# Expert blocks' second weight matrices fetched by GpSimd through a table of row numbers

## The chip, the cores and the metric

The kernel runs on all 8 cores of one Trainium2 chip, one launch. The time is that of the slowest core, in microseconds (us). Before the change it is 532.73 us, the median of 3 runs (532.52 to 533.09). The profile shows core 4, the slowest.

## The reference, cut to what matters

```python
xn = layernorm(x)                                  # x: 4 x 2048 x 256
x + attention(xn) + moe(xn)

# attention: 16 heads of 64; 4 local heads look at neighbouring buckets,
# 12 heads attend to their own bucket and to a softmax mixture of buckets, then @ w_out + b_out

# moe: 64 routed experts (256 -> 64 -> 256, top 8 by the router) and 2 shared ones (256 -> 512 -> 256)
for W1, B1, W2, B2, e in experts:
    h = silu(xf @ W1 + B1) @ W2 + B2
    acc += where(ti == e, tw, 0).sum(-1)[:, None] * h
shared = sum_i silu(xf @ SW1[i] + SB1[i]) @ SW2[i] + SB2[i]
```

## The kernel before

Each core owns half of one batch's tokens, 1024 of them, and computes for them everything; no core talks to another. All products are float32, made of three passes: every operand is split into a high part (rounded to the format float32r) and a low part (what is left), and TensorE multiplies high by high, high by low and low by high (L556 to L558, a helper of all products).

First comes the attention, in eight pairs of heads (0 to 7), each with its weights in `wst`, split into `wh` and `wl` by GpSimd (L517, L519). Softmax rows are scaled by their inverse sums on GpSimd (`mul`, L536), turned by TensorE (`pt`, L681) and multiplied by the values (L696). The order of all this work is one list, `SCHEDULE`, which a function writes out by hand. Every engine walks the list and does the steps that it has a function for, so a step that is late on one engine holds all later steps on that engine.

Then come the expert blocks, 40 of them: 8 shared blocks (128 hidden columns each) and 32 routed blocks (two experts of 64 hidden columns each). Block k's weights are one row of 512 numbers for each of the 128 partitions: columns 0 to 255 the first matrix, 256 to 511 the second. They pass through four slots (`SLOTS`), block k in slot k % 4:

- SP loads `stage` (the tile `work`) with one transfer of 256 KB (`load_block`, L467). Blocks 0 to 3 wait for `cw_ready`; block k later waits for `block_split` k - 3, that is until block k - 4 has been split and its raw numbers aren't needed any more.
- ScalarE copies all 512 columns to the high part `ffn_h` (the tile `mixed_h`, step `w`, L932), after the load's semaphore and, from block 4 on, after the last product that reads the slot's old contents.
- GpSimd subtracts the high part and leaves the low part `ffn_l` (the tile `mixed_l`, L541), and counts `block_split`. TensorE's first product of the block waits for it.

The steps `w` of blocks 0 to 3 stand in the last pair's attention (blocks 0 and 1, then the split of that pair's output weights, then blocks 2 and 3), those of later blocks each behind the second product of the block four before. Between the attention and the experts' work stand the last pair's softmax steps.

A block is worked in two tiles of 512 tokens. Per tile TensorE makes the hidden values (`h`, six products), ScalarE applies silu (L941), VectorE multiplies by the routing weights in a routed block (`scale`, L1182, two operands in SBUF), ScalarE makes the high part (L952), VectorE the low part (L1188, two operands in SBUF), and TensorE adds the second matrix's products into PSUM (`y`, six products). `y` runs two tiles behind `h`. Once per routed block VectorE spreads the next block's routing weights over the partitions (`spread`, L1173).

Of the kernel before, what the change touches and what calls it, by code (L numbers as in the profile page):

```python
# [23 lines left out]
P = 128  # L24
# [4 lines left out]
B, T, D = 4, 2048, 256  # L29
H, LOCAL_H, DH, BUCKETS = 16, 4, 64, 64  # L30
W = T // BUCKETS
DC = D // P
# [5 lines left out]
PAIRS = H // 2  # L38
# [19 lines left out]
FTILES = OWN // FT  # L58
# [4 lines left out]
QKV = 3 * P  # L63
PAIR_W = DC * QKV + D
BLOCK_W = DC * P + D


C_IDENT, C_MASK, C_BOUT = 0, P, 4 * P
# [119 lines left out]
def program(nc, a, out):  # L188
    with ExitStack() as ctx:
        def sb(name, shape, dt=F32):  # L190
            return ctx.enter_context(nc.sbuf_tensor(name, shape, dt))

        def sem(name):
            return ctx.enter_context(nc.semaphore(name))
# [78 lines left out]
        logit, chosen, prob = (work[:, OWN + i * SUBS * E:OWN + (i + 1) * SUBS * E].rearrange("p (n e) -> p n e", e=E)  # L273
                               for i in range(3))
        stage = work[:, 0:SLOTS * BLOCK_W].rearrange("p (s k) -> p s k", s=SLOTS)
        top = sb("top", [P, SUBS, K_TOP])
        tsum = sb("tsum", [P, SUBS])
        tinv = sb("tinv", [P, SUBS])
# [14 lines left out]
        w_in = [sem(f"w_in{k}") for k in range(2)]  # L293
        sw_in = sem("sw_in")
        stage_in = [sem(f"stage_in{k}") for k in range(SLOTS)]
        consts_ready = sem("consts_ready")
        q_zeroed = sem("q_zeroed")
        sort_zeroed = sem("sort_zeroed")
# [132 lines left out]
        def _(sp):  # L431
# [29 lines left out]
            def load_block(k):  # L461
                if k >= SLOTS:
                    sp.wait_ge(block_split, k - SLOTS + 1)
                else:

                    sp.wait_ge(cw_ready, FTILES)
                sp.dma_start(stage[:, k % SLOTS, :], a["block_w"][k]).then_inc(stage_in[k % SLOTS], 16)  # L467

            load_x(0)
            load_x(1)  # L470
# [24 lines left out]
        @block.gpsimd  # L495
        def _(pool):
            def norm(k):

                if k < OWN_PARTS:
                    return  # L500
                pool.wait_ge(ln_step, LN_STEPS * (k + 1))
                for n in X_PARTS[k][1::2]:
                    nc.gpsimd.tensor_scalar(normed_tile(n), raw_tile(n), rstd[:, n:n + 1], shift[:, n:n + 1], ALU.mult, ALU.add
                                            ).then_inc(norm_odd_others, 1)

            def seed():

                pool.wait_ge(consts_in, 16)
                for k in range(OWN_PARTS):
                    pool.wait_ge(x_in[k], 16)  # L510
                nc.gpsimd.tensor_tensor(acc[:], xb[:, 0:OWN_TILES], bout.unsqueeze(1).to_broadcast([P, OWN_TILES, D]), ALU.add
                                        ).then_inc(seeded, 1)

            def split_columns(p, cols, hi, lo):

                if hi is not w_hi or p > 0:
                    nc.gpsimd.tensor_copy(wh[:, p % 2, cols], wst[:, p % 2, cols]).then_inc(hi, 1)  # L517
                pool.wait_ge(hi, p + 1)
                nc.gpsimd.tensor_tensor(wl[:, p % 2, cols], wst[:, p % 2, cols], wh[:, p % 2, cols].bitcast(F32), ALU.subtract  # L519
                                        ).then_inc(lo, 1)  # L520

            def splitw(p):
                pool.wait_ge(w_in[p % 2], 16 * (p // 2 + 1))
                if p >= 2:
                    wait_full(pool, *LAST_OF[p - 2])
                split_columns(p, slice(0, DC * QKV), w_hi, w_split)

            def splitwo(p):
                if p >= 2:
                    wait_full(pool, "op", p - 2, 3)  # L530
                split_columns(p, slice(DC * QKV, PAIR_W), wo_hi, wo_split)

            def mul(p, n):
                g = groups_of(p)
                pool.wait_ge(p_inv, nth["inv", p, n])
                nc.gpsimd.tensor_tensor(probs_of(p, n), probs_of(p, n), rinv[:, slot_of(p, n), 0:g].unsqueeze(2).to_broadcast(  # L536
                    [P, g, BANK // g]), ALU.mult).then_inc(p_done, 1)

            def w(k):
                pool.wait_ge(block_hi, k + 1)  # L540
                nc.gpsimd.tensor_tensor(ffn_l[:, k % SLOTS, :], stage[:, k % SLOTS, :], ffn_h[:, k % SLOTS, :].bitcast(F32),  # L541
                                        ALU.subtract).then_inc(block_split, 1)

            nc.gpsimd.memset(qz[:], 0.0)
            nc.gpsimd.memset(ptz[:], 0.0).then_inc(q_zeroed, 1)
            does = dict(norm=norm, seed=seed, splitw=splitw, splitwo=splitwo, mul=mul, w=w)
            for step in SCHEDULE:
                if step[0] in does:
                    does[step[0]](*step[1:])
# [265 lines left out]
        def _(act):  # L815
# [111 lines left out]
            def w(k):  # L927

                act.wait_ge(stage_in[k % SLOTS], 16 * (k // SLOTS + 1))
                if k >= SLOTS:  # L930
                    act.wait_ge(y_done, nth["y", k - SLOTS, FTILES - 1])
                nc.scalar.activation(ffn_h[:, k % SLOTS, :], stage[:, k % SLOTS, :], ACT.Copy).then_inc(block_hi, 1)  # L932
# [282 lines left out]
                    does[step[0]](*step[1:])  # L1215


INPUTS = dict(x=(T, D), consts=(P, C_ALL), pair_w=(PAIRS, P, PAIR_W), sort=(len(SINKS), P, 2 * BUCKETS), block_w=(BLOCKS, P, BLOCK_W))


def build_program():
# [68 lines left out]
```

## Time and profile before

| | |
|---|---|
| median of 3 runs | 532.73 us |
| span of the profiled execution (core 4) | 530.8 us; the other cores 529.5 to 530.6 |
| what lies around that span, against the median | 1.9 us |
| TensorE busy | 507.0 us, 96% |
| VectorE busy | 361.2 us, 68% |
| ScalarE busy | 284.3 us, 54% |
| GpSimd busy | 112.0 us, 21%, 102 instructions |
| 40 block loads on SP | 256 KB each, 2.6 us from issue to landing |

The profiled execution's own time is given by its span alone; what lies around it is taken as the difference to the median. Busy time is that of instructions that compute; the issue of a transfer is not counted in it. A row of a timeline shows when an instruction began, how long it took, and in brackets how long the engine had been idle before it and whose result ended that. In the chain and in the waits L numbers are lines of the kernel before. A TensorE product's end is modelled, so products overlap in the timeline; the distance between their starts is the measure.

### The profile page before, as it was taken

The page shows a single profiled execution, that of the slowest core. Times are in us where ns is not written, and L with a number is a line of the kernel's source. Part 1 is how long each engine was busy: PE and PEld are TensorE (multiplying, and loading weights), DVE is VectorE, ACT ScalarE, POOL GpSimd, SP SyncE. Part 2 cuts the span into 40 slices and gives each one's busy share as a digit, 9 for nine tenths or more (in the row PEclk, how much of TensorE's full clock was granted, in tenths as well). Part 3 has the DMA queues.
Part 4 walks back from the last instruction along what each step waited for, and adds up shares of the span by engine and source line. Part 5 has one row for each costly group of instructions (what it writes and reads, how often), then busy time and mean ns, then how long its engine had stood idle before and what let it go on. Part 6 is the DMA issues. An engine that isn't in the chain of part 4 may idle for free.

```text
span 530.8 us, 10988 instructions; the slowest of 8 cores (529.5 to 530.8 us)
## 1 busy us (share of the span) xinstructions
PE 507.0 (96%) x3554; PEld 432.9 (82%) x3554; DVE 361.2 (68%) x645; ACT 284.3 (54%) x512; POOL 112.0 (21%) x102
## 2 busy tenths in 40 slices
PE   4959989999999999999999999999999999999996
PEld 3857878988989999899899788888777777777774
DVE  4595677786776867857567232577777777777774
ACT  3616546456465574564667745554554554545552
POOL 4251315004031040030105202122112112122200
PEclk9969999999999999999999999999999999999999
DMA  8540060100101001200002001211111211211002
GB/s 221 150 80 0 11 77 2 46 2 1 47 2 47 2 1 46 82 1 1 1 4 80 18 23 41 59 41 40 61 40 41 60 41 40 60 41 41 0 2 79
DMA packets 14374, 21.66 MB, mean 41 GB/s; under 512 B 2800, under 2 KB 8048, under 8 KB 14320
## 3 DMA queue, kind: packets, MB, share of 16 engines
q1 hardware_dynamic: 14032, 20.38, 14.7%
q10 hardware_dynamic: 288, 0.59, 0.6%
q8 instruction: 31, 0.51, 0.4%
q14 instruction: 23, 0.19, 0.1%
HBM read 17.82 MB, written 1.05 MB: 36 GB/s over the span
## 4 chain that ended last, share of the span: by engine, by line
PE 62%; DVE 20%; issue 8%; ACT 7%; DMA 2%; DVEq 1%; ACTq 0%; POOL 0%; SPq 0%; POOLq 0%
PE ps L556 13%; PE ps L558 12%; PE ps L557 12%; PE ps L620 8%; DVE shared L1182 7%; PE ps L696 5%; DVE shared L1173 4%; ACT shared L941 2%; ACT mixed_h L932 2%; PE ps L648 2%; PE ps L673 2%; DVE wl L1188 2%; DMA xb<-in_x 2%; PE ps L681 1%; DVE pr L1056 1%
## 5 line engine op out<-in xcount | busy, mean ns | idle before, releaser
L952 ACT ACTIVATE wh<-shared 128x512 fp32r<-128x512 f32 x80 | 50.6, 633 | 96.5 <-DVE shared L1182 87.2
L1188 DVE TENSOR_TENSOR wl<-shared,wh 128x512 fp32r<-128x512 f32 x80 | 54.7, 684 | 61.8 <-ACT wh L952 61.8
L541 POOL TENSOR_TENSOR mixed_l<-work,mixed_h 128x512 fp32r<-128x512 f32 x40 | 51.9, 1300 | 187.9 <-ACT mixed_h L932 187.9
L1182 DVE TENSOR_TENSOR shared<-shared 128x512 f32<-128x512 f32 x64 | 60.3, 942 | 14.8 <-ACT shared L941 14.6
L556 PE MATMUL ps<-wh,mixed_h 128*128 128x512 f32 x160 | 64.5, 403 | 1.7 <-DVE wl L1188 1.5
L556 PE MATMUL ps<-xh,mixed_h 128*128 128x512 f32 x160 | 62.8, 393 | 0.0
L558 PE MATMUL ps<-wh,mixed_l 128*128 128x512 f32 x160 | 62.5, 391 | 0.0
L557 PE MATMUL ps<-wl,mixed_h 128*128 128x512 f32 x160 | 62.4, 390 | 0.0
L558 PE MATMUL ps<-xh,mixed_l 128*128 128x512 f32 x160 | 62.3, 390 | 0.0
L557 PE MATMUL ps<-xl,mixed_h 128*128 128x512 f32 x160 | 62.3, 389 | 0.0
L846 ACT ACTIVATE kv<-ps 64x256 f32<-64x256 f32 (+1 forms) x72 | 39.6, 621 | 38.9 <-PE ps L558 38.7
L941 ACT ACTIVATE shared<-ps,consts 128x512 f32<-128x512 f32 x80 | 54.0, 674 | 11.6 <-PE ps L558 10.2
L536 POOL TENSOR_TENSOR pr<-pr,rinv 128x512 f32<-128x512 f32 x20 | 20.8, 1042 | 181.3 <-DVE rinv L1067 181.3
L1008 DVE COPY kv<-ps 64x256 f32<-64x256 f32 (+1 forms) x72 | 44.8, 638 | 16.0 <-ACT kv L846 10.7
L620 PE MATMUL ps<-rt,rows_x 128*128 128x128 f32 x384 | 52.2, 286 | 0.0
L1023 DVE TENSOR_TENSOR mixed_l<-ps,mixed_h 128x512 fp32r<-128x512 f32 x48 | 32.4, 687 | 28.0 <-ACT mixed_h L875 27.9
L620 PEld LDWEIGHTS ps<-rt,rows_x 128*128 128x128 f32 x384 | 47.7, 196 | 1.2
L556 PEld LDWEIGHTS ps<-wh,mixed_h 128*128 128x128 f32 x160 | 30.0, 187 | 17.4 <-issue 12.1
L1173 DVE STREAM_SHUFFLE shared<-cwq 128x1024 f32<-128x1024 f32 x32 | 42.2, 1318 | 0.0
L556 PE MATMUL ps<-xh,wh 128*128 128x512 f32 x96 | 38.9, 405 | 0.0
L558 PE MATMUL ps<-xh,wl 128*128 128x512 f32 x96 | 37.6, 391 | 0.0
L557 PE MATMUL ps<-xl,wh 128*128 128x512 f32 x96 | 37.5, 390 | 0.0
(152 smaller groups left out, 1003.2 us busy)
## 6 DMA issues: line engine op xcount, KB each, us to landing
work<-in_block_w SPq DMA_DIRECT2D x40, 256.0 KB, 2.6
wst<-in_pair_w SPq DMA_DIRECT2D x7, 512.0 KB, 3.9
others<-in_x SPq DMA_DIRECT2D x2, 512.0 KB, 13.1
rows_x<-shared SPq DMA_DIRECT2D x8, 128.0 KB
rows_x<-others SPq DMA_DIRECT2D x8, 128.0 KB
out<-acc SPq DMA_DIRECT2D x4, 256.0 KB, 2.5
consts<-in_consts SPq DMA_DIRECT2D x1, 566.0 KB, 10.4
xb<-in_x SPq DMA_DIRECT2D x2, 256.0 KB, 5.7
```

The source lines that it names most:

```text
L541: nc.gpsimd.tensor_tensor(ffn_l[:, k % SLOTS, :], stage[:, k % SLOTS, :], ffn_h[:, k % SLOTS, :].bitcast(F32), ALU.subtract).then_inc(bloc ...
L556: pe.matmul(outp, ah, bh, start=start, stop=False)
L557: pe.matmul(outp, ah, bl, start=False, stop=False)
L558: return pe.matmul(outp, al, bh, start=False, stop=stop)
L620: last = pe.matmul(psum("mix", p, g, c)[:, j * P:(j + 1) * P], rows_x[:, GROUP * g + j, c::DC], rt[:].rearrange("p s r u -> p (s r u)"), s ...
L846: last = nc.scalar.activation(to, src, ACT.Copy)
L941: nc.scalar.activation(hid[:, n % 2, :], psum("h", k, t), ACT.Silu, bias=bias[:, k:k + 1]).then_inc(*free_of(("h", k, t)))
L952: nc.scalar.activation(gh[:, n % 2, :], hid[:, n % 2, :], ACT.Copy).then_inc(g_hi, 1)
L1008: last = nc.vector.tensor_copy(to, src)
L1173: nc.vector.stream_shuffle(cwb[:, r % 2, :], cwq[:], [r] * (E // 2)).then_inc(cwb_ready, 1)
L1182: nc.vector.tensor_tensor(src, src, cwb[:, r % 2, t * FT:(t + 1) * FT], ALU.mult).then_inc(hid_scaled, 1)
L1188: nc.vector.tensor_tensor(gw[:, n % 2, :], hid[:, n % 2, :], gh[:, n % 2, :].bitcast(F32), ALU.subtract).then_inc(g_ready, 1)
```

## The change

The second matrix of each block leaves the array `in_block_w` and becomes an array of its own, `in_block_w2`, with 40 x 128 rows of 256 numbers. SP's load of a block shrinks to the first 256 columns (128 KB). The other 256 columns are fetched by GpSimd with an indirect transfer: for each partition it reads a row number from column k of the table `row_of` (value 128 k + partition, written once with iota) and takes that row. Four transfers are issued ahead of GpSimd's work on block 0, once `cw_ready` holds; from then on the transfer for block k + 4 stands right behind the subtraction of block k, with a wait for that subtraction. ScalarE's copy waits for both transfers.

```diff
@@ program @@
+        row_of = sb("row_of", [P, BLOCKS], mybir.dt.int32)
...
+        second_in = [sem(f"second_in{k}") for k in range(SLOTS)]
+        rows_named = sem("rows_named")
@@ sync, load_block @@
-                sp.dma_start(stage[:, k % SLOTS, :], a["block_w"][k]).then_inc(stage_in[k % SLOTS], 16)
+                sp.dma_start(stage[:, k % SLOTS, 0:FIRST_W], a["block_w"][k]).then_inc(stage_in[k % SLOTS], 16)
@@ gpsimd @@
+            def fetch_second(k):
+
+                nc.gpsimd.indirect_dma_start(stage[:, k % SLOTS, FIRST_W:BLOCK_W], None, a["block_w2"],
+                                             bass.IndirectOffsetOnAxis(ap=row_of[:, k:k + 1], axis=0)
+                                             ).then_inc(second_in[k % SLOTS], 16)
+
             def w(k):
+                if k == 0:
+                    pool.wait_ge(cw_ready, FTILES)
+                    pool.wait_ge(rows_named, 1)
+                    for first in range(SLOTS):
+                        fetch_second(first)
                 pool.wait_ge(block_hi, k + 1)
                 nc.gpsimd.tensor_tensor(ffn_l[:, k % SLOTS, :], stage[:, k % SLOTS, :], ffn_h[:, k % SLOTS, :].bitcast(F32),
                                         ALU.subtract).then_inc(block_split, 1)
+                if k + SLOTS < BLOCKS:
+                    pool.wait_ge(block_split, k + 1)
+                    fetch_second(k + SLOTS)
...
             nc.gpsimd.memset(ptz[:], 0.0).then_inc(q_zeroed, 1)
+            nc.gpsimd.iota(row_of[:], pattern=[[P, BLOCKS]], base=0, channel_multiplier=1).then_inc(rows_named, 1)
@@ scalar, w @@
                 act.wait_ge(stage_in[k % SLOTS], 16 * (k // SLOTS + 1))
+                act.wait_ge(second_in[k % SLOTS], 16 * (k // SLOTS + 1))
```

On GpSimd, from the last softmax products of pair 6 to the expert blocks, this stands in a row before (`wl<-wst,wh` is the split of the last pair's output weights, `pr` its probabilities):

```order
L536 TENSOR_TENSOR pr<-pr,rinv 128x512 [waits p_inv] x2
L541 TENSOR_TENSOR mixed_l<-work,mixed_h 128x512 [waits block_hi] x2
L517 CAST wh<-wst 128x256 [waits bank_full3]
L519 TENSOR_TENSOR wl<-wst,wh 128x256 [waits wo_hi]
L541 TENSOR_TENSOR mixed_l<-work,mixed_h 128x512 [waits block_hi] x2
L536 TENSOR_TENSOR pr<-pr,rinv 128x512 [waits p_inv] x2
L541 TENSOR_TENSOR mixed_l<-work,mixed_h 128x512 [waits block_hi] x36
```

And this stands there now, up to the last softmax products (L545 is the indirect transfer, L556 the subtraction, L540 the softmax product):

```order
L545 DMA work<-in_block_w2,row_of 128x256 [waits cw_ready,rows_named]
L545 DMA work<-in_block_w2,row_of 128x256 x3
L556 TENSOR_TENSOR mixed_l<-work,mixed_h 128x512 [waits block_hi]
L545 DMA work<-in_block_w2,row_of 128x256 [waits block_split]
L556 TENSOR_TENSOR mixed_l<-work,mixed_h 128x512 [waits block_hi]
L545 DMA work<-in_block_w2,row_of 128x256 [waits block_split]
L521 CAST wh<-wst 128x256 [waits bank_full3]
L523 TENSOR_TENSOR wl<-wst,wh 128x256 [waits wo_hi]
L556 TENSOR_TENSOR mixed_l<-work,mixed_h 128x512 [waits block_hi]
L545 DMA work<-in_block_w2,row_of 128x256 [waits block_split]
L556 TENSOR_TENSOR mixed_l<-work,mixed_h 128x512 [waits block_hi]
L545 DMA work<-in_block_w2,row_of 128x256 [waits block_split]
```

Eight transfers stand now ahead of the softmax products, four of them between subtractions; behind them subtraction and transfer take turns up to block 35. On SP the loads keep their places, and only their width changes. Before:

```order
L467 DMA work<-in_block_w 128x512 [waits cw_ready] x4
L467 DMA work<-in_block_w 128x512 [waits block_split] x36
```

Now, with the same waits and half the columns:

```order
L471 DMA work<-in_block_w 128x256 [waits cw_ready] x4
L471 DMA work<-in_block_w 128x256 [waits block_split] x36
```

The other engines keep their instructions and their order.

## Rows read from the trace of the kernel before

**Rows 1.** The table by stretch: busy us and count per engine, TensorE clock, DMA.

```profile
core 4: us, PE busy (x) PEld busy (x) DVE busy (x) ACT busy (x) POOL busy (x), PEclk, DMA share, GB/s
...
346.00:486.00 140.00, 139.47 (x594) 109.75 (x593) 106.74 (x148) 71.77 (x123) 32.65 (x25) 1.00 0.16 46
```

**Rows 2.** GpSimd's timeline, last shared and routed blocks: start us, us, line, idle before.

```profile
335.51 1.30 POOL L541 TENSOR_TENSOR mixed_l<-work,mixed_h 128x512 fp32r<-128x512 f32 x1 [4.14 <-ACT mixed_h L932]
340.95 1.28 POOL L541 TENSOR_TENSOR mixed_l<-work,mixed_h 128x512 fp32r<-128x512 f32 x1 [4.14 <-ACT mixed_h L932]
...
403.88 1.29 POOL L541 TENSOR_TENSOR mixed_l<-work,mixed_h 128x512 fp32r<-128x512 f32 x1 [4.41 <-ACT mixed_h L932]
```

**Rows 3.** The chain that ended last, 398 to 412 us: start us, us, what.

```profile
403.12 0.62 ACT mixed_h L932
...
404.48 1.18 DVE shared L1182
405.66 0.90 DVE shared L1173
```

**Rows 4.** The waits, 346 to 512 us: who waited for whom, us, times, longest.

```profile
ACT wh L952 <- DVE shared L1182: 81.7, 59, 1.9
...
DVE shared L1182 <- ACT shared L941: 13.3, 28, 0.5
```

**Rows 5.** VectorE's timeline, one routed block.

```profile
403.31 0.69 DVE L1188 TENSOR_TENSOR wl<-shared,wh 128x512 fp32r<-128x512 f32 x1 [0.88 <-ACT wh L952]
404.48 1.24 DVE L1182 TENSOR_TENSOR shared<-shared 128x512 f32<-128x512 f32 x1 [0.47 <-ACT shared L941]
...
405.65 1.32 DVE L1173 STREAM_SHUFFLE shared<-cwq 128x1024 f32<-128x1024 f32 x1
406.87 0.68 DVE L1188 TENSOR_TENSOR wl<-shared,wh 128x512 fp32r<-128x512 f32 x1
```

**Rows 6.** TensorE's weight loads, timeline of the same block.

```profile
401.95 0.19 PEld L556 LDWEIGHTS ps<-wh,mixed_h 128*128 128x128 f32 x1 [0.39 <-issue]
```

**Rows 7.** GpSimd's timeline around the first four blocks.

```profile
261.27 1.04 POOL L536 TENSOR_TENSOR pr<-pr,rinv 128x512 f32<-128x512 f32 x1 [0.71 <-DVE rinv L1067]
281.31 2.55 POOL L541 TENSOR_TENSOR mixed_l<-work,mixed_h 128x512 fp32r<-128x512 f32 x2 [19.00 <-ACT mixed_h L932]
283.80 0.40 POOL L517 CAST wh<-wst 128x256 fp32r<-128x256 f32 x1
284.34 0.73 POOL L519 TENSOR_TENSOR wl<-wst,wh 128x256 fp32r<-128x256 f32 x1
285.90 2.52 POOL L541 TENSOR_TENSOR mixed_l<-work,mixed_h 128x512 fp32r<-128x512 f32 x2 [0.83 <-ACT mixed_h L932]
291.39 2.05 POOL L536 TENSOR_TENSOR pr<-pr,rinv 128x512 f32<-128x512 f32 x2 [2.97 <-DVE rinv L1067]
```

**Rows 8.** What touches the stage buffer: duration ns min/median/max; landing us.

```profile
L467 SPq DMA_DIRECT2D work<-in_block_w x40: 327/328/1048, 218.3 to 485.6; - x40
...
DMA to landing us min/median/max: 2.3/2.6/4.4
```

**Rows 9.** GpSimd's groups of instructions: busy us, mean ns.

```profile
L511 POOL TENSOR_TENSOR acc<-xb,consts 128x2048 f32<-128x2048 f32 x1 | 4.5, 4492 | 0.0
```

**Rows 10.** VectorE's timeline at the first expert products.

```profile
293.51 0.69 DVE L1188 TENSOR_TENSOR wl<-shared,wh 128x512 fp32r<-128x512 f32 x1 [1.37 <-ACT wh L952]
294.80 0.69 DVE L1188 TENSOR_TENSOR wl<-shared,wh 128x512 fp32r<-128x512 f32 x1 [0.60 <-ACT wh L952]
```

**Rows 11.** TensorE's timeline at the same place.

```profile
294.35 0.47 PE L556 MATMUL ps<-wh,mixed_h 128*128 128x512 f32 x1 [0.44 <-DVE wl L1188]
...
295.78 1.03 PE L681 MATMUL ps<-consts,pr 128*128 128x128 f32 x8
```

**Rows 12.** ScalarE's timeline: the high parts of blocks 0, 1 and 4.

```profile
280.53 1.15 ACT L932 ACTIVATE mixed_h<-work 128x512 fp32r<-128x512 f32 x2
...
301.17 0.62 ACT L932 ACTIVATE mixed_h<-work 128x512 fp32r<-128x512 f32 x1
```

More of the change, by code:

```diff
@@ L65 @@
 BLOCK_W = DC * P + D
+FIRST_W = DC * P
 C_IDENT, C_MASK, C_BOUT = 0, P, 4 * P
@@ L1215, in _ @@
                     does[step[0]](*step[1:])
-INPUTS = dict(x=(T, D), consts=(P, C_ALL), pair_w=(PAIRS, P, PAIR_W), sort=(len(SINKS), P, 2 * BUCKETS), block_w=(BLOCKS, P, BLOCK_W))
+INPUTS = dict(x=(T, D), consts=(P, C_ALL), pair_w=(PAIRS, P, PAIR_W), sort=(len(SINKS), P, 2 * BUCKETS), block_w=(BLOCKS, P, FIRST_W),
+              block_w2=(BLOCKS * P, D))
 def build_program():
@@ L1269 @@
     second = np.concatenate([sw2.reshape(SHARED_BLOCKS, P, D), w2.reshape(ROUTED_BLOCKS, P, D)])
-    block_w = np.concatenate([np.concatenate([s1, r1]), second], axis=2)
+    block_w = np.concatenate([s1, r1])
+    block_w2 = second.reshape(BLOCKS * P, D)
     biases = np.concatenate([sb1.reshape(SHARED_BLOCKS, P), b1.reshape(ROUTED_BLOCKS, P), sb2.reshape(ES * DC, P)]).T
@@ L1286 @@
             "in_sort": np.ascontiguousarray(sort.reshape(len(SINKS), P, 2 * BUCKETS)),
-            "in_block_w": np.ascontiguousarray(block_w)})
+            "in_block_w": np.ascontiguousarray(block_w),
+            "in_block_w2": np.ascontiguousarray(block_w2)})
     r = run_bass_kernel_spmd(build_program(), maps, core_ids=list(range(CORES)))
```

## Prediction

> **What bounds the kernel now.** I read the table by stretch first, then GpSimd's timeline, the chain of waits, and VectorE's timeline. The expert blocks take most of what follows 288 us. In the table by stretch TensorE looks full from 346 to 486 us, 139.47 of 140 us [rows 1]. The reader should not stop there. GpSimd's subtraction L541 comes once per expert block, so the distance between two of them is the block's period. In the last shared blocks that is 340.95 - 335.51 = 5.44 us. In the routed blocks it is 4.41 idle + 1.29 busy = 5.70 us [rows 2]. Both kinds have the same 24 products, so a routed block loses about 0.27 us somewhere. The weight load at 401.95 shows where: 0.39 us in which TensorE has nothing to load, once per block [rows 6].
>
> The chain of waits says what holds it. It runs over ScalarE's copy L932, the scaling L1182 and the shuffle L1173 on VectorE [rows 3], and over no product. The waits agree: ScalarE's L952 waits 81.7 us for VectorE's L1182, in 59 waits, and L1182 13.3 us for ScalarE [rows 4]. So routed blocks turn on a loop of ScalarE and VectorE, with TensorE just behind. VectorE's timeline shows what lengthens the loop. The L1182 at 404.48 takes 1.24 us where its undisturbed sisters take about 0.69, as L1188 of the same size does [rows 5]. It ends at 405.72, and GpSimd's L541 at 403.88 ends at 405.17 [rows 2]: 0.55 us later, about what an unhindered one has left of its 0.69. Both read two operands from SBUF. VectorE waited for GpSimd. (Trainium skill, SBUF — State Buffer, "Who interferes with whom": a VectorE instruction with two SBUF inputs is locked out while a GpSimd instruction that reads SBUF runs. The trace agrees.)
>
> This gives two places where GpSimd matters. One is after each L541 in a routed block, where VectorE's next two-input instruction is L1188 at 406.87 [rows 5]. The other is the row of GpSimd's work from 281 to 293 us, with two softmax products at its end [rows 7].
>
> **The change, part by part.** Write D for the time that one indirect transfer keeps GpSimd. The trace has none on that engine, so D is bounded from the rows. Below: a 256 KB transfer takes SP's sequencer 0.327 us [rows 8]. Above: the longest GpSimd instruction, 4.49 us [rows 9]. GpSimd must form 128 row addresses, which is far more like its 128-partition work on one block (1.29 us, rows 2) than like either end. I take D = 1.3, and keep both ends.
>
> (Trainium skill, DMA: Bandwidth & Descriptors, "Latency and other measured facts": the first byte of a GpSimd transfer comes after about 1 us, of an SP one after about 0.6. No run here shows it yet. Read as an estimate of D it would be 1.0, and the sum below would come out within 0.1 us.)
>
> 1. SP's 40 loads become half as large. They take 2.6 us to land [rows 8] and are issued right after the subtraction of four blocks earlier. No one waits for them: worth 0.
>
> 2. The table of row numbers is one small instruction behind the two memsets, ahead of a stretch in which GpSimd waits for weights: 0.
>
> 3. The first four transfers. GpSimd ends its softmax products at 261.27 + 1.04 = 262.31 and is idle until 281.31 [rows 7], 19.0 us. Four transfers take 4 x 1.3 = 5.2 us there, at the upper end 18.0, and still fit. The copy of block 0 begins at 280.53 [rows 12] and needs only the first: 0.
>
> 4. Transfers 4 to 7 stand between the subtractions of blocks 0 to 3, and ahead of the two softmax products L536. These begin at 291.39, last 2.05, and end at 293.44 [rows 7]. Without waits GpSimd's work from 281.31 is 2.55 + 2.52 (four subtractions) + 1.27 (copy and subtraction from 283.80 to 285.07) + 2.05 = 8.39 us. Each transfer first waits for the subtraction before it to be complete, 0.14 us, as between the copy that ends at 284.20 and L519 at 284.34. So L536 ends at 281.31 + 8.39 + 4 x (D + 0.14) = 290.26 + 4D. For D = 1.3 that is 295.46. TensorE turns these results at 295.78 [rows 11]: just in time. But L536 now starts at 293.41, and VectorE's L1188 has two SBUF inputs and starts at 293.51 [rows 10]. It has to wait until the first L536 ends, 294.4, and perhaps the second, 295.5. TensorE's product at 294.35 waits for it [rows 11]. Cost: 0.9 us for one L536, 1.9 for both; if D is under 0.8 nothing meets and it is 0. From D = 1.4 on, the turned results themselves are late: 290.26 + 4D - 295.8, which is 2.5 us for D = 2.0. TensorE has no spare here, and what it loses is lost. I take 0.8.
>
> 5. From block 8 on one transfer per block. GpSimd is idle 4.41 us between two subtractions [rows 2], so it has room for D + 0.14 up to D = 4.2. The transfer for block k + 4 is issued right after the subtraction of block k, and ScalarE copies the slot 4 x 5.70 us after its last copy. That leaves (403.12 + 22.8) - 405.3 = 20 us [rows 3] for forming and landing: 0 for the data. Whether forming the addresses also shuts VectorE out is the open price. A two-input instruction on VectorE needs the way that GpSimd's reads use. The transfer reads 128 numbers and writes descriptors. I take it that it doesn't hold the read way for its length: 0. The other case is rival C.
>
> 6. ScalarE gets one more wait per block, for a transfer that landed about 15 us earlier: under 0.02 us each in its sequencer, and L932 is on the chain. 40 of them are at most 0.8 us; I take 0.1, since the waits in the chain overlap the instruction before.
>
> Sum: 0.8 + 0.1 = 0.9 us, of which I drop the tenth as finer than the parts are known. The profiled execution's span is 530.8 us, and the median of the timed runs 532.73, 1.9 us more for what lies around it. 530.8 + 0.8 + 1.9 = 533.5 us. A median moves by 0.2% at 1.07 us; below that I count it as no change. 533.5 lies within.
>
> **The rivals.**
>
> B, D is long, but keeps no one out. Then step 4 decides: the softmax products end at 290.26 + 4D. D = 2.0 gives +2.5, D = 2.5 gives +4.5: 535 to 537. It needs D above 1.6 to leave the band. For it: every row needs a number read and two addresses made. Against it: a GpSimd instruction over 512 columns and two inputs takes only 1.29.
>
> C, the transfer holds VectorE's second read way, the side of slower. In a routed block: L541 ends at 405.17, L1182 runs until 405.72, the transfer would take the way then and keep it until 405.72 + D. L1188 wants to start at 406.87 [rows 5]. The price is D - 1.15 in the loop that sets the period, and below D = 1.15 nothing. Transfers follow the subtractions of blocks 0 to 35 (the last load of before is issued at 485.6, rows 8). The subtraction at 340.95 [rows 2] is block 10's, so 26 of them, blocks 10 to 35, fall beside scaled blocks. D = 1.3 gives 26 x 0.15 = 4, D = 1.5 gives 9, D = 2.0 gives 22 us: with step 4's 0.8 to 2.5 that is 537, 543, 557. For it: L541 does shut L1182 out, in 29 of the 32 routed blocks (one of them in rows 5). Against it: an instruction that reads one number per partition has no cause to read throughout. (Trainium skill, SBUF — State Buffer, same section: the lock is kept for the whole instruction, but descriptor generation needs the write side, which tensor_tensor leaves free; the latter is called inferred. The first half makes C, the second my forecast. No row here settles it.)
>
> D', the transfer is longer than 4.2 us. Then GpSimd is the pace, 1.29 + 0.14 + D > 5.70, and step 4 alone gives over 11 us: above 545. Against it: the longest GpSimd row is a four times larger instruction.
>
> E, faster. If the transfer pushes the next L541 behind L1182, VectorE isn't held for 0.55 and the period falls to TensorE's 5.44: up to 26 x 0.26 = 6.8 us. That takes GpSimd busy past 409.6, so D over 4.2, and step 4 then costs more than is won. Only an unforeseen shift makes it faster. Equally the change could do less than it says only if the loads were on the path, and they aren't.
>
> **How the numbers follow.** My case (D about 1.3 or less, nothing held) 0.42. B 0.25, C 0.25, D' 0.03, E 0.05. B and C are slower by over 0.2% nearly throughout; small ones of both fall within, and a long meeting in step 4 leaves my case. Slower 0.54, same 0.41, faster 0.05. My case's own range is 532.5 to 534.6. The whole range reaches over B to C with D = 1.5: 532.4 to 543.0. It leaves out long holds and D', about 0.15, and faster, 0.05.
>
> **What would show it.** Per step: four transfers on GpSimd soon after 262 us; the softmax products L536 (now L540) late by 1 to 2 us, and the L1188 of 293.51 lengthened or late; the distance of two subtractions in routed blocks still 5.70 us and L1188 after the shuffle still 0.68 us. A longer distance with a lengthened or late L1188 is C. The same distance and a larger gap before 295.78 is B. ScalarE waiting for a transfer in the copy of a block, or GpSimd with less than 1 us idle per block, would make steps 5 and 1 wrong. A shorter distance would be E, and my account of the loop's slack would be wrong.

## The result and the profile after

The changed kernel takes 534.49 us against 532.68 us for the kernel before. The ratio of the runs is 1.0036, with a 95% interval of 1.0022 to 1.005, so the change costs about 1.8 us (1.2 to 2.7 by the interval). In some executions the cores of one die (cores 0 to 3 or 4 to 7) show a lower granted clock and the time is some per cent longer, here in one of five (561.23 us); all medians and ratios from here on leave these out. The profiled execution took 534.48 us, with spans of 530.2 to 532.8 us; the slowest is now core 6. Two lines of its page, the first of part 1 and one of part 5 (out<-in, count, busy us, mean ns, idle before):

```profile
PE 508.1 (95%) x3554; PEld 432.9 (81%) x3554; DVE 363.6 (68%) x645; ACT 284.4 (53%) x512; POOL 151.4 (28%) x143
...
L545 POOL DMA_INDIRECT work<-in_block_w,row_of x40 | 39.1, 977 | 28.9 <-POOL mixed_l L556 27.9
```

GpSimd's busy time grew by 39 us and the kernel's time by 1.8, so nearly all of it lies beside other work. One transfer keeps GpSimd 0.98 us. What it costs shows only in where the other engines' work stands. Four stretches, measured on GpSimd's timeline, cut the run so that each holds one step of the prediction:

| stretch (us) | before, 8 cores | after, cores 0-3 | after, cores 4-7 |
|---|---|---|---|
| F: first softmax product of pair 5 to that of pair 6 | 34.94 | 34.95 | 34.94 |
| A: second softmax product of pair 6 to the first subtraction; now with four transfers in it | 20.04 | 20.05 | 20.76, 21.54, 20.70, 20.87 |
| B: first subtraction to the fifth; now with four transfers in it | 20.62 to 20.65 | 21.65 to 21.67 | 21.66 to 21.69 |
| C: fifth to the fortieth | 205.10 to 205.17 | 205.19 to 205.26 | 205.21 to 205.32 |

So B lost 1.03 us on every core, A lost 0.66 to 1.5 us on the four cores of one die and nothing on the others, and C 0.1 to 0.2 us. Since the slowest core sets the time, A and B add up: 1.0 + 0.7 to 1.5 + 0.1, less what differs between the cores' beginnings.

GpSimd's timeline of core 6 in stretches A and B (start us, us, line, idle before), to be read against [rows 7]:

```profile
262.62 1.15 POOL L545 DMA_INDIRECT work<-in_block_w,row_of  x1 [0.17 <-issue]
264.08 0.95 POOL L545 DMA_INDIRECT work<-in_block_w,row_of  x1 [0.30 <-issue]
...
282.11 1.29 POOL L556 TENSOR_TENSOR mixed_l<-work,mixed_h 128x512 fp32r<-128x512 f32 x1 [14.59 <-ACT mixed_h L952]
284.17 0.96 POOL L545 DMA_INDIRECT work<-in_block_w,row_of  x1 [0.77 <-POOL mixed_l L556]
285.15 1.28 POOL L556 TENSOR_TENSOR mixed_l<-work,mixed_h 128x512 fp32r<-128x512 f32 x1
...
294.54 1.29 POOL L545 DMA_INDIRECT work<-in_block_w,row_of  x1 [0.77 <-POOL mixed_l L556]
295.85 2.05 POOL L540 TENSOR_TENSOR pr<-pr,rinv 128x512 f32<-128x512 f32 x2
```

Two numbers matter in it. The instruction is short, 0.96 us, but it begins 0.77 us after the subtraction that it waits for. Together they put 285.15 - 282.11 - 1.28 = 1.76 us between two subtractions. The softmax products begin 13.74 us after the first subtraction in place of 10.08. TensorE then waits for them, where it did not before [rows 11]:

```profile
295.14 0.47 PE L575 MATMUL ps<-wh,mixed_h 128*128 128x512 f32 x1 [0.45 <-DVE wl L1208]
...
297.05 0.63 PE L700 MATMUL ps<-consts,pr 128*128 128x128 f32 x4 [0.29 <-POOL pr L540]
298.05 0.63 PE L700 MATMUL ps<-consts,pr 128*128 128x128 f32 x4 [0.37 <-POOL pr L540]
298.43 0.48 PE L575 MATMUL ps<-xh,mixed_h 128*128 128x512 f32 x1
```

The product behind the turned probabilities starts 3.29 us after the product at 295.14. Before, it was 296.57 against 294.35 [rows 11], 2.22 us:

```profile
296.57 0.48 PE L556 MATMUL ps<-xh,mixed_h 128*128 128x512 f32 x1
```

The difference, 1.07 us, is the loss of stretch B. VectorE's timeline of the same core shows that its subtraction of two SBUF operands met the softmax products as well, but the second one (294.80 in rows 10) and not the first:

```profile
294.30 0.69 DVE L1208 TENSOR_TENSOR wl<-shared,wh 128x512 fp32r<-128x512 f32 x1 [1.37 <-ACT wh L972]
295.60 2.86 DVE L1208 TENSOR_TENSOR wl<-shared,wh 128x512 fp32r<-128x512 f32 x1 [0.61 <-ACT wh L972]
```

The second takes 2.86 us in place of 0.69, although it begins 0.25 us before the first softmax product, and it ends 0.56 us after the last of them. This costs nothing: TensorE's next products on `wh` and `wl` stand behind those of the next tile, start at 300.83 and don't wait.

What A lost is in ScalarE's timeline, core 6 first, then core 5 of the same execution. "remote" stands there for a wait that nothing in this core's profile ends:

```profile
266.68 0.60 ACT L894 ACTIVATE mixed_h<-ps 128x512 fp32r<-128x512 f32 x1
268.45 0.66 ACT L932 ACTIVATE aoh<-ps 128x256 fp32r<-128x256 f32 x2 [1.17 <-remote]
```

```profile
266.72 0.66 ACT L932 ACTIVATE aoh<-ps 128x256 fp32r<-128x256 f32 x2 [1.47 <-remote]
```

TensorE has a gap of 0.49 us ahead of 268.31 on core 6, inside a run of equal products. ScalarE's stop ends about 6 us after the first of the four transfers begins, on cores 4 to 7 and on none of cores 0 to 3.

### The profile page after: what moved, and what is told of

Read it like the earlier page. It is cut to its first block, busy times and chain, and to the rows that moved or that the text cites. A ratio compares the mean times of both kernels' runs of the same rounds, so it can differ in the third digit from the quotient of the medians.

```text
span 532.8 us, 11107 instructions; the slowest of 8 cores (530.2 to 532.8 us)
## 1 busy us (share of the span) xinstructions
PE 508.1 (95%) x3554; PEld 432.9 (81%) x3554; DVE 363.6 (68%) x645; ACT 284.4 (53%) x512; POOL 151.4 (28%) x143
## 2 busy tenths in 40 slices
DMA packets 16294, 21.67 MB, mean 41 GB/s; under 512 B 3440, under 2 KB 13808, under 8 KB 16240
## 4 chain that ended last, share of the span: by engine, by line
PE 60%; DVE 19%; issue 8%; ACT 6%; POOL 3%; DMA 2%; DVEq 1%; ACTq 1%; SPq 0%; POOLq 0%
PE ps L575 13%; PE ps L577 12%; PE ps L576 12%; PE ps L639 8%; DVE shared L1202 8%; PE ps L715 5%; DVE shared L1193 4%; ACT shared L961 2%; ACT mixed_h L952 2%; PE ps L667 2%; PE ps L692 2%; DMA xb<-in_x 2%; DVE wl L1208 1%; PE ps L700 1%; PE ps L682 1%
## 5 line engine op out<-in xcount | busy, mean ns | idle before, releaser
L1208 DVE TENSOR_TENSOR wl<-shared,wh 128x512 fp32r<-128x512 f32 x80 | 56.8, 711 | 60.8 <-ACT wh L972 60.8
L556 POOL TENSOR_TENSOR mixed_l<-work,mixed_h 128x512 fp32r<-128x512 f32 x40 | 52.1, 1303 | 124.5 <-ACT mixed_h L952 124.5
L540 POOL TENSOR_TENSOR pr<-pr,rinv 128x512 f32<-128x512 f32 x20 | 20.8, 1043 | 178.4 <-DVE rinv L1087 178.4
L545 POOL DMA_INDIRECT work<-in_block_w,row_of x40 | 39.1, 977 | 28.9 <-POOL mixed_l L556 27.9
```

Of the source, the lines that this page charges most:

```text
L1208: nc.vector.tensor_tensor(gw[:, n % 2, :], hid[:, n % 2, :], gh[:, n % 2, :].bitcast(F32), ALU.subtract).then_inc(g_ready, 1)
```

## The experiments

All are timed in turns with the kernel before, whose median was 532.75, 532.26 and 532.41 us in the three sets of runs. The first and the third set ran on one chip, the second on another. The stretches below are those of the table above.

### Transfers 4 to 7 behind the softmax products

```diff
-                if k + SLOTS < BLOCKS:
+                if SLOTS <= k + SLOTS < BLOCKS and k >= SLOTS:
                     pool.wait_ge(block_split, k + 1)
                     fetch_second(k + SLOTS)
@@ mul, behind the product @@
+                if (p, n) == (PAIRS - 1, 1):
+                    pool.wait_ge(block_split, SLOTS)
+                    for k in range(SLOTS, 2 * SLOTS):
+                        fetch_second(k)
```

> The changed kernel, but the transfers for blocks 4 to 7 are issued behind the last pair's two softmax products instead of between the subtractions of blocks 0 to 3. Theory (step 4 costs: the products come late because transfers and their waits stand ahead of them): from the first subtraction to the fifth it takes 20.6 us as in the kernel before, not 21.66, and the time is 1.0 us below the changed kernel's, about 533.4. Rival (the loss in this stretch comes from the transfers as such, wherever they stand): 21.6 us again, and no gain.

Measured: 533.39 us, ratio 1.001 (1.0 to 1.0019), 1.1 us below the changed kernel. B is 20.62 to 20.65 us on all cores, to the hundredth that of the kernel before. A is still 20.65 to 21.50 us on cores 4 to 7. So all of B's loss came from transfers standing ahead of the softmax products, and the rest of the change's cost is elsewhere.

### Plain transfers from GpSimd

```diff
-                nc.gpsimd.indirect_dma_start(stage[:, k % SLOTS, FIRST_W:BLOCK_W], None, a["block_w2"],
-                                             bass.IndirectOffsetOnAxis(ap=row_of[:, k:k + 1], axis=0)
-                                             ).then_inc(second_in[k % SLOTS], 16)
+                nc.gpsimd.dma_start(stage[:, k % SLOTS, FIRST_W:BLOCK_W], a["block_w2"][k * P:(k + 1) * P, :]
+                                    ).then_inc(second_in[k % SLOTS], 16)
```

> The changed kernel with plain transfers from GpSimd in place of the indirect ones, at the same places. Theory (the queue and its issue cost, not the row numbers): one transfer keeps GpSimd about 1.0 us as the indirect one's 0.96, the stretch of the first four blocks is again 21.5 to 21.7 us, and the time 534.5 within 0.5. Rival (reading the row numbers costs): the transfer is shorter by 0.3 us or more, so the stretch shrinks by up to 4 x 0.3 = 1.0 us and the time falls to 533.5.

Measured: 533.86 us, ratio 1.0017 (1.0008 to 1.0026). The rival's side: the plain transfer is shorter, and stretch B is 21.27 to 21.29 us. A is 20.04 or 20.05 us on all cores: no stop of ScalarE anywhere. GpSimd, VectorE and TensorE of core 5:

```profile
280.92 1.29 POOL L555 TENSOR_TENSOR mixed_l<-work,mixed_h 128x512 fp32r<-128x512 f32 x1 [16.74 <-ACT mixed_h L951]
282.77 0.55 POOL L545 DMA_DIRECT2D work<-in_block_w  x1 [0.56 <-POOL mixed_l L555]
...
291.85 2.05 POOL L540 TENSOR_TENSOR pr<-pr,rinv 128x512 f32<-128x512 f32 x2
```

```profile
293.12 1.35 DVE L1207 TENSOR_TENSOR wl<-shared,wh 128x512 fp32r<-128x512 f32 x1 [1.37 <-ACT wh L971]
```

```profile
294.61 0.47 PE L574 MATMUL ps<-wh,mixed_h 128*128 128x512 f32 x1 [1.11 <-DVE wl L1207]
```

Here the softmax products are in time for TensorE (they end at 293.90). But they now run while VectorE's subtraction of two SBUF operands (L1188 of the kernel before) becomes ready, at 293.12. It takes 1.35 us in place of 0.69, and TensorE's wait for that grows from 0.44 [rows 11] to 1.11 us. This is the meeting that step 4 described, by itself. (Trainium skill, SBUF — State Buffer, "Who interferes with whom": such a VectorE instruction is shut out while a GpSimd instruction reads SBUF. The trace agrees: 0.67 us more.)

### SP loads both parts

```diff
                 sp.dma_start(stage[:, k % SLOTS, 0:FIRST_W], a["block_w"][k]).then_inc(stage_in[k % SLOTS], 16)
+                sp.dma_start(stage[:, k % SLOTS, FIRST_W:BLOCK_W], a["block_w2"][k * P:(k + 1) * P, :]
+                             ).then_inc(second_in[k % SLOTS], 16)
```

GpSimd's `fetch_second` calls are gone.

> The arrays are split as in the changed kernel, but SP loads both parts with a plain transfer each and GpSimd issues none (it still writes the table). Theory (all cost is in what GpSimd issues): the time of the kernel before, 532.7, within 0.2%, and no wait of ScalarE at 267 us. Rival (the second wait of ScalarE per block, or the 1 KB rows, cost something): 40 x 0.02 = 0.8 us more, or a longer period than 5.70 us in the routed blocks.

Measured: 533.05 us, ratio 1.0006 (0.9996 to 1.0015). A 20.04, B 20.62 to 20.64, C 205.09 to 205.24 us, no stop. Twice as many transfers, half as long rows and ScalarE's second wait together can't be told from nothing.

### The first four transfers 30 us earlier

```diff
@@ splitw @@
                 split_columns(p, slice(0, DC * QKV), w_hi, w_split)
+                if p == PAIRS - 1:
+                    pool.wait_ge(cw_ready, FTILES)
+                    pool.wait_ge(rows_named, 1)
+                    for first in range(SLOTS):
+                        fetch_second(first)
```

The same lines are gone from `w`.

> The changed kernel, but the first four transfers are issued at about 231 us, behind the last weight split, where GpSimd is idle for 28 us. In the changed kernel cores 4 to 7 lose 0.7 to 1.5 us around 267 us, in a wait of ScalarE of 1.2 to 1.5 us that nothing in the profile ends, just after these four transfers. Theory 1 (the four transfers' traffic or first use causes it): the wait moves with them to 231 to 240 us or goes, and the stretch from the last softmax product of pair 6 to the first subtraction is 20.05 us on all cores. Theory 2 (it belongs to the place in the program, for example to the fetch of instructions there): the wait stays at 267 us on some cores. If it goes for good, the time falls by 0.7 to 1.2 us.

Measured: 535.51 us, ratio 1.0047 (1.0034 to 1.006). A is 20.04 us on all cores. F, which holds the transfers now, is 34.95 us on cores 0 to 3 and 35.68, 35.87, 35.95 and 36.73 us on cores 4 to 7. One line of the waits of core 7, the slowest (us in total, times, longest):

```profile
ACT kv L865 <- remote: 3.2, 1, 3.2
```

Cores 5 and 6 have such a wait of 0.6 us, and core 4 none that is named, though TensorE stops there too. So the stop goes with the transfers, not with the place in the program; moving them made it no smaller.

### One indirect transfer at the very start

```diff
             nc.gpsimd.iota(row_of[:], pattern=[[P, BLOCKS]], base=0, channel_multiplier=1).then_inc(rows_named, 1)
+            pool.wait_ge(rows_named, 1)
+            nc.gpsimd.indirect_dma_start(tried[:], None, a["block_w2"],
+                                         bass.IndirectOffsetOnAxis(ap=row_of[:, 0:1], axis=0)).then_inc(tried_in, 16)
```

The first of the four transfers waits in addition until this one has landed, which it did long before.

> The changed kernel with one more indirect transfer, into a spare tile, right behind the table of row numbers at about 5 us, where GpSimd waits for weights. The earlier runs: on cores 4 to 7 ScalarE stops for 1 to 3 us some microseconds after the first four indirect transfers, wherever these stand, and not with plain transfers from GpSimd. Theory 1 (the first indirect transfer of a run causes it, once): it moves to the first 15 us and the stretch from the last softmax product of pair 6 to the first subtraction is 20.05 us on all cores. Since that time lies beside the loads of x, up to 1 us is won. Theory 2 (four indirect transfers close together cause it): nothing at the start, and cores 4 to 7 again show 20.7 to 21.5 us.

Measured: 534.28 us, ratio 1.0036 (1.0023 to 1.005). The single transfer runs at 5.60 us for 1.11 us, and no wait of this kind follows it. A is 20.68, 21.42, 20.64 and 21.48 us on four cores and 20.04 on the other four. So it isn't the first transfer of a run. The four cores are 0 to 3 this time. In the second set of runs it was cores 0 to 3 in all three kernels with four indirect transfers in a row, in the first set cores 4 to 7 in both, and in the profile of the changed kernel cores 4 to 7. The two sets ran on different chips, so as far as this is on record each chip has its one die that stops.

Nor does the loading of instructions end the stop. ScalarE of core 3 goes on at 267.18 us in this run, and from 253 to 268.2 us that core's DMA engines move nothing but the four transfers' packets; its next block of instructions is read at 268.26.

### The first four transfers apart

```diff
@@ splitw, behind the split of the last pair's weights @@
...
+                    for first in range(SLOTS):
+                        if first:
+                            wait_full(pool, "sorted", PAIRS - 2, first)
+                        fetch_second(first)
```

The two waits ahead of them are as in the run above, and the calls in `w` are gone.

> The changed kernel, but the first four indirect transfers stand apart: the first at about 231 us, the others each behind one product of pair 6, at about 240, 245 and 249 us. So far the stop of ScalarE came on the cores of one die, about 6 us after the first of four indirect transfers in a row, at 262 us as at 232 us, and neither after one single transfer at 5 us nor with plain ones. Theory 1 (four close together): no stop anywhere, the stretch from the last softmax product of pair 6 to the first subtraction and the one ahead of it are 20.05 and 34.94 us on all cores, and 0.7 to 1.2 us are won. Theory 2 (something that comes once, behind the first transfers into the stage buffer, however they are spaced): the stretch ahead, 34.94 us, grows by 0.7 to 1.8 us on four cores.

Measured: 533.27 us, ratio 1.0011 (1.0002 to 1.002). GpSimd's timeline of core 0:

```profile
231.38 1.15 POOL L552 DMA_INDIRECT work<-in_block_w,row_of  x1 [0.16 <-issue]
241.22 0.95 POOL L552 DMA_INDIRECT work<-in_block_w,row_of  x1 [8.69 <-PE ps L579]
246.32 0.94 POOL L552 DMA_INDIRECT work<-in_block_w,row_of  x1 [4.16 <-PE ps L579]
249.73 0.94 POOL L552 DMA_INDIRECT work<-in_block_w,row_of  x1 [2.46 <-PE ps L579]
```

F is 34.95 or 34.96 and A 20.04 to 20.07 us on all eight cores: the stop is gone, and 1.2 us with it, on the chip on which the four in a row stopped cores 4 to 7. B stays at 21.67 to 21.73.

### Two and two

The same with blocks 0 and 1 at 232 us and blocks 2 and 3 at the old place.

```diff
@@ w, k == 0 @@
-                    for first in range(SLOTS):
+                    for first in (2, 3):
                         fetch_second(first)
@@ splitw, behind the split of the last pair's weights @@
...
+                    for first in (0, 1):
+                        fetch_second(first)
```

> The changed kernel with two of the first four indirect transfers at about 232 us and two at their old place at about 262 us. If the number in a row counts, neither stretch (34.94 and 20.05 us in the undisturbed case) is lengthened, or both by less; if it is a matter of the fourth transfer, the second stretch alone is lengthened; if of the first ones, the first stretch alone.

Measured: 533.15 us, ratio 1.0012 (1.0002 to 1.0021); F 34.95, A 20.04 or 20.05 us on all cores. Two in a row stop nothing, neither the first two nor the fourth.

### The transfer for block k + 3 behind the subtraction of block k

```diff
-                if k + SLOTS < BLOCKS:
-                    pool.wait_ge(block_split, k + 1)
-                    fetch_second(k + SLOTS)
+                if k >= 1 and k + SLOTS - 1 < BLOCKS:
+                    pool.wait_ge(block_split, k)
+                    fetch_second(k + SLOTS - 1)
```

> The changed kernel, but behind the subtraction of block k stands the transfer for block k + 3, which waits for the subtraction before, long done. This takes away the wait for the subtraction just issued. Theory (the 0.77 us idle between a subtraction and its transfer is the way of the completion through the semaphore): the gap falls to 0.3 us, as between two transfers that wait for nothing, or less; and since only three transfers stand ahead of the softmax products, the first four blocks take 20.6 to 21.0 us in place of 21.66. Rival (the gap is GpSimd's own change from one kind of work to the other): it stays at 0.77 and the stretch falls only by what the fourth transfer costs, to 20.6 to 21.2 us.

Measured: 532.67 us, ratio 1.001 (1.0001 to 1.0019). GpSimd's timeline of core 3:

```profile
286.71 1.27 POOL L556 TENSOR_TENSOR mixed_l<-work,mixed_h 128x512 fp32r<-128x512 f32 x1
288.14 0.98 POOL L545 DMA_INDIRECT work<-in_block_w,row_of  x1 [0.15 <-POOL mixed_l L556]
...
347.31 1.29 POOL L556 TENSOR_TENSOR mixed_l<-work,mixed_h 128x512 fp32r<-128x512 f32 x1 [3.15 <-ACT mixed_h L952]
348.75 1.24 POOL L545 DMA_INDIRECT work<-in_block_w,row_of  x1
```

The gap is 0.15 us in place of 0.77, so 0.6 us of it was the wait for the subtraction's completion. B is 20.62 to 20.65 us, as before the change; since only three transfers stand ahead of the softmax products here, B alone doesn't say how much of this is the shorter gap. A is lengthened on cores 0 to 3 as in the others with four in a row. The lower row is of a routed block: the transfer takes 1.24 us there. It begins while VectorE is at its two-input scaling, which goes on for another 0.4 us.

### Two transfers per block

```diff
                     fetch_second(k + SLOTS)
+                    if k >= SLOTS:
+                        if k >= 2 * SLOTS:
+                            pool.wait_ge(spare_in[k % SLOTS], 16 * (k // SLOTS - 1))
+                        nc.gpsimd.indirect_dma_start(spare[:, k % SLOTS, :], None, a["block_w2"],
+                                                     bass.IndirectOffsetOnAxis(ap=row_of[:, k:k + 1], axis=0)
+                                                     ).then_inc(spare_in[k % SLOTS], 16)
```

> The changed kernel with a second indirect transfer, into a spare tile, behind each of the transfers for blocks 8 to 39. GpSimd is then busy with transfers from 2.1 to about 4.3 us after the start of a subtraction, which lies over VectorE's L1188 (2.99) and L1182 (3.58), both with two inputs in SBUF. Rival C of the prediction (an indirect transfer keeps VectorE's second read way): one of these two is lengthened or late by up to 0.9 us and the period of 5.72 us grows by as much, 24 times, about 15 to 20 us in all. Theory (nothing is kept from VectorE): period 5.72 to 5.75 us and no more than 0.5 us in all.

It issues 32 more transfers, each behind one of the kernel's own; 26 of them lie beside scaled blocks, not 24 as the expectation says.

Measured: 534.33 us, ratio 1.0054 (1.0037 to 1.0071). Two of the six runs took 536.3 and 536.5 us, and no profile shows why; so the times alone leave room for 1 us or so. In the profiled run C is 205.19 to 205.26 us, as in the changed kernel. GpSimd, then VectorE of core 3:

```profile
400.98 0.96 POOL L547 DMA_INDIRECT work<-in_block_w,row_of  x1 [0.77 <-POOL mixed_l L558]
402.22 1.17 POOL L566 DMA_INDIRECT spare<-in_block_w,row_of  x1 [0.27 <-issue]
404.62 1.29 POOL L558 TENSOR_TENSOR mixed_l<-work,mixed_h 128x512 fp32r<-128x512 f32 x1 [1.24 <-ACT mixed_h L960]
```

```profile
401.90 0.67 DVE L1216 TENSOR_TENSOR wl<-shared,wh 128x512 fp32r<-128x512 f32 x1
402.49 0.68 DVE L1210 TENSOR_TENSOR shared<-shared 128x512 f32<-128x512 f32 x1
```

Both two-input instructions of VectorE overlap a transfer, the second lies wholly in one, and they take 0.67 and 0.68 us, their undisturbed time. The second transfer takes 1.17 us in place of 0.95. So of the two it is the transfer that gives way. The distance of two subtractions in routed blocks is 5.69 to 5.72 us, in the changed kernel too, but for one to three in a run that are 0.1 to 0.3 us longer.

The changed kernel's own shared blocks say the same. GpSimd, then VectorE of core 6:

```profile
323.11 0.96 POOL L545 DMA_INDIRECT work<-in_block_w,row_of  x1 [0.77 <-POOL mixed_l L556]
```

```profile
323.19 0.69 DVE L1208 TENSOR_TENSOR wl<-shared,wh 128x512 fp32r<-128x512 f32 x1 [2.03 <-ACT wh L972]
```

VectorE's instruction begins 0.08 us after the transfer and isn't held, and here the transfer isn't longer either. It is longer only where it begins while such an instruction is already running: that one goes on for 0.35 us and the transfer is 0.22 us longer in this experiment, 0.40 and 0.28 in the one before, 0.47 and 0.36 in the last one below. The sizes fit a short part near the transfer's beginning that has to wait for VectorE; no row shows this part itself.

### GpSimd's subtraction held until the scaling is done

The kernel before, without any of the change, in the routed blocks:

```diff
             def w(k):
                 pool.wait_ge(block_hi, k + 1)
+                if k - 2 >= SHARED_BLOCKS:
+                    pool.wait_ge(hid_scaled, nth["h", k - 2, 0] - SHARED_BLOCKS * FTILES)
```

> The kernel before, with one wait more: in the routed blocks GpSimd's subtraction waits until VectorE's scaling L1182, which it used to shut out, is done. Theory (the routed period of 5.73 us is long because L1182 waits 0.55 us for the subtraction, on the ScalarE-VectorE loop): L1182 takes 0.69 us in every block, the period falls to 5.44 to 5.55 us, TensorE's own, and the time by 5 to 8 us, to 525 to 528. Rival (the loop is held elsewhere, or the subtraction now shuts out L1188 behind the shuffle for as long): the period stays within 0.05 us of 5.73.

Measured: 525.96 us, ratio 0.9878 (0.9863 to 0.9893). The period is 5.440 us. GpSimd, then VectorE of core 2, against [rows 2, 5]:

```profile
403.38 1.30 POOL L543 TENSOR_TENSOR mixed_l<-work,mixed_h 128x512 fp32r<-128x512 f32 x1 [4.15 <-DVE shared L1184]
```

```profile
402.55 0.69 DVE L1184 TENSOR_TENSOR shared<-shared 128x512 f32<-128x512 f32 x1 [0.48 <-ACT shared L943]
...
403.17 1.34 DVE L1175 STREAM_SHUFFLE shared<-cwq 128x1024 f32<-128x1024 f32 x1
404.39 0.83 DVE L1190 TENSOR_TENSOR wl<-shared,wh 128x512 fp32r<-128x512 f32 x1
```

The scaling takes 0.69 us in place of 1.24. The subtraction now lies beside the shuffle, which reads one operand and isn't hindered, and makes L1190 0.14 us longer. C falls from 205.13 to 198.62 us. This shows that the prediction's reading of [rows 3, 5] was the bound: the loop of ScalarE and VectorE with the 0.55 us in it, and TensorE's 5.44 right under it.

### All three together

The changed kernel with its first four transfers apart, transfers 4 to 7 behind the softmax products, and the subtraction held: the three edits above, joined.

> The changed kernel with the first four transfers spread as above, those for blocks 4 to 7 behind the softmax products, and GpSimd's subtraction held until VectorE's scaling L1182 is done. With that wait alone the kernel before took 526.4 us in place of 532.3, with a routed period of 5.44 us. Theory (the indirect transfers cost nothing once they stand where no one waits for GpSimd): 526.4 us within 0.2%, period 5.44 to 5.46 us. Rival (with the loop short, TensorE's pace leaves no room and the transfers behind the later subtraction meet VectorE): a period of 5.5 us or more, 528 us or more.

Measured: 524.56 us, ratio 0.9848 (0.9835 to 0.9861). F 34.95 or 34.96, A 20.04 to 20.06, B 20.62 to 20.66, C 198.91 to 198.92 us, period 5.440. One block of core 0:

```profile
396.48 1.30 POOL L564 TENSOR_TENSOR mixed_l<-work,mixed_h 128x512 fp32r<-128x512 f32 x1 [2.05 <-DVE shared L1210]
398.56 1.32 POOL L556 DMA_INDIRECT work<-in_block_w,row_of  x1 [0.77 <-POOL mixed_l L564]
```

The transfers are all there, 1.32 us long where they begin while VectorE is at its scaling, and the period is TensorE's. Both versions beat both kernels. That this one came out 1.4 us below the one without indirect transfers isn't explained by the stretches from 225 us on: they are equal or up to 0.3 us longer here. The two were timed in different sets of runs on different chips, and what lies ahead of these stretches differs by as much (the second softmax product of pair 6 starts between 259.62 and 262.01 us in the one, 258.78 and 260.52 in the other). It stays open; no gain from indirect transfers is claimed.

## Why the prediction was right or wrong

The forecast was 533.5 us and no change; measured are 534.49 us and slower by 0.36%. The time is within the range, even within that of my own case (532.5 to 534.6), and "slower" had the larger chance with 0.54. But it got there by another path than my case's, and that the sum is off by only 1 us is partly luck: of B's 1.03 us none came by the way that I priced, and A's loss I had at 0. By the steps:

- **Bound and loop.** Right: holding the subtraction gave 5.440 us per block, and the time fell by 6.3 us.
- **D.** Taken as 1.3, measured 0.96 (1.15 for the first). It is the lower half of the bounds, nearest to the 1.29 us row all the same.
- **Steps 1, 2 and 6** (SP's loads, the table, ScalarE's second wait). Nothing, as said: SP loading both parts changes nothing that can be told, and ScalarE's second wait in 35 blocks left C within 0.1 us.
- **Step 3, the failed step**: "Four transfers take 4 x 1.3 = 5.2 us there, at the upper end 18.0, and still fit", cost 0. The transfers did fit GpSimd's idle time. What I left out is that four in a row stop ScalarE and TensorE for a moment on one die, 0.66 to 1.5 us on its four cores and 0.66 on core 6, the slowest. It moved with the transfers (the earlier four) and went when they were set apart, in fours and in twos. Nothing in the trace of before could show it, but step 3 looked at GpSimd alone.
- **Step 4**, right in place, wrong in the path that it priced. The 0.8 us stood for TensorE waiting for VectorE's first L1188, shut out by the softmax products. In the changed kernel the products come too late to meet that one. They shut out the next one for 2.2 us, which no one waits for, and TensorE waits for the products' own results: 1.03 us. The term that was mis-sized is the wait for the subtraction. It was put at 0.14 us, from a pair of compute instructions, and is 0.77 ahead of a transfer. With D 0.96 each transfer adds 1.76 us, not 1.44, though D itself was put too long. In the step's own formula 1.76 us is a D of 1.62: 290.26 + 4 x 1.62 - 295.8 = 0.94 us, near the measured loss. With the measured D and the wait of 0.14 the softmax products would have ended at 294.1, ahead of their need at 295.78. Taking the transfers away from there gave B its 20.6 us again. The priced path, VectorE's first L1188 shut out, shows by itself with plain transfers, for 0.67 us.
- **Step 5 and rival C.** The routed period is 5.72 us after against 5.73 before, and the routed blocks of the changed kernel decide little, since the transfer ends 3.03 us after the start of a subtraction and L1188 starts at 2.99 [rows 2, 5]. In its shared blocks L1188 begins 0.08 us into a transfer, doubled transfers put the routed blocks' two-input instructions beside one, and none of them was held. C is refuted.
- **Rival B**, with 0.25, is what happened in stretch B, and its sign came true (the same distance of subtractions, a larger gap ahead of the turned results). But the lateness came from the wait rather than from a long D.
- **D' and E** are refuted by D itself: GpSimd still idles 2.67 us per routed block.

What keeps the stop of ScalarE and TensorE in step 3 from being explained is that the profile names nothing that ends it. Shown are its conditions: indirect transfers, four close together, one die, about 6 us after the first. Its cause stays open, and whether three would do wasn't tried.

## What to carry to other kernels

Moving transfers to an idle engine costs what stands behind them in that engine's program order, and the wait for the engine's own last instruction can be nearly half of it (0.77 of 1.73 us here). Give such a transfer a guard that is long satisfied (one block earlier), and put it behind, not ahead of, short work that the bound engine waits for. And where VectorE and GpSimd both read two operands from SBUF, look for the instruction that takes twice its usual time: ordering the two by one semaphore was worth 6.3 us here, over three times what the change under study cost.

## What the runs showed of the hardware that I had not expected

- Four indirect transfers in a row, 1.2 us apart, are followed by a stop on the four cores of one die of the chip, seen in the profiled execution of all six kernels that have it. ScalarE stops for 1.1 to 1.5 us (0.6 to 3.2 where the transfers stood earlier), TensorE for 0.35 to 0.49 us in the changed kernel. Two in a row, four spread over 18 us, one at the start, and four plain ones in a row are not followed by one.
- A GpSimd transfer that waits for GpSimd's own last subtraction begins 0.77 us after it (indirect) or 0.56 us (plain); without that wait 0.15.
- An indirect transfer over 128 rows of 1 KB keeps GpSimd 0.96 us, a plain one of the same bytes 0.55. Where it begins while VectorE is at an instruction with two SBUF inputs, the indirect one takes 1.17 to 1.32 us; where such an instruction begins after it, 0.96. VectorE's takes no longer in either case. (Trainium skill, SBUF — State Buffer, "Who interferes with whom": descriptor generation needs the pair's write side, which tensor_tensor leaves free; this is called inferred. The rows agree for VectorE, which loses nothing, and for transfers that begin first; for one that begins under a running tensor_tensor they differ, it loses 0.2 to 0.36 us.)
- A VectorE instruction with two SBUF inputs that began 0.25 us before two softmax products of GpSimd waited for both, 2.86 us in place of 0.69.
